# Turned rows kept on chip in the first stage and stored during the routing; half of the normalising on ScalarE; two stages written out

## The edit

The turned rows of all groups stay in one on-chip buffer (64 KB in each partition); ScalarE evacuates into it, and the small product reads it. Their store to xnT_d becomes four transfers of 2 MB issued in the routing, behind the loads that the routing issues; the loads of six weight arrays of the mixer move from the end of the first stage to the same place. Of the four tiles of a group VectorE normalises two and ScalarE two. The loops of the first and of the expert stage become straight code, and with fixed indices the gathers read the token list directly instead of through a copy of four columns.

```diff
@@ the first stage @@
-            r_tokens, r_route = Region("r_tokens", TILES * D_MODEL), Region("r_route", 6144)
+            r_turned, r_tokens, r_route = Region("r_turned", KT * TOKENS), Region("r_tokens", 9480), Region("r_route", 6144)
...
-            a_xT = [r_tiles.take(KT, GROUP * P) for _ in range(2)]
+            turned = r_turned.take(KT, TOKENS)
...
             def quads(eng, quad):
-
-                quad(0)
-                with eng.Fori(1, QUADS - 1) as i:
+                for i in range(QUADS):
                     quad(i)
-                quad(QUADS - 1)
+
+            def group_of(g):
+                return turned[:, :, g * GT:(g + 1) * GT]
...
                     def put(g, b):
                         sp.wait_ge(a_norm, g + 1)
+                        sp.wait_ge(a_half, g + 1)
...
                         dve.wait_ge(a_rstd, g + 1)
+                        after(dve, a_half, g - 1)
...
-                        for t in range(GROUP):
+                        for t in range(GROUP // 2):
                             last = nc.vector.tensor_scalar(a_xn[b][:, t, :], ...)
...
-                    def store(g, b, n):
+                    def normalise(g, b, n):
+                        h = b % 2
+                        act.wait_ge(a_shift, g + 1)
+                        after(act, a_turned, g - AHEAD + 1)
+                        after(act, a_put[b], 16 * n)
+                        for t in range(GROUP // 2, GROUP):
+                            last = nc.scalar.activation(a_xn[b][:, t, :], a_in[b][:, t, :], ACT.Identity, scale=rstd[h][:, t:t + 1], bias=shift[h][:, t:t + 1])
+                        last.then_inc(a_half, 1)
+
+                    def keep(g, b):
                         h = b % 2
                         act.wait_ge(a_turned, g + 1)
-                        after(act, a_stored[h], 16 * n)
-                        after(act, a_small, g - 1)
-                        nc.scalar.activation(a_xT[h], a_T[h][:, :, :], ACT.Copy).then_inc(a_evac, 1)
-                        act.wait_ge(a_evac, g + 1)
-                        act.dma_start(xnT_d[:, :, bass.ds(g * GT, GT)], a_xT[h]).then_inc(a_stored[h], 16)
+                        nc.scalar.activation(group_of(g), a_T[h][:, :, :], ACT.Copy).then_inc(a_evac, 1)
...
                     def quad(i):
                         for b in range(AHEAD):
                             g = AHEAD * i + b
-                            store(g, b, 2 * i + b // 2)
-                            if not (isinstance(i, int) and g == 0):
+                            if g + 1 < GROUPS:
+                                normalise(g + 1, (b + 1) % AHEAD, i + (b + 1) // AHEAD)
+                            keep(g, b)
+                            if g:
                                 copy_small(g - 1, (b - 1) % AHEAD, 2 * i + (b - 1) // 2)
@@ the routing, SyncE, after its own four loads @@
+                    for dst, src in ((col[:, :], cols), (win[:, :, :], w_in), (wl1[:, :, :], w_lora1), (wl2[:, :], w_lora2), (wl2s[:, :], w_lora2s),
+                                     (wout[:, :, :], w_out)):
+                        sp.dma_start(dst, src).then_inc(weights_in, 16)
+                    for n in range(4):
+                        part = slice(n * (TOKENS // 4), (n + 1) * (TOKENS // 4))
+                        sp.dma_start(xnT_d[:, :, part], turned[:, :, part]).then_inc(x_stored, 16)
@@ the expert stage @@
-                    with pool.Fori(0, E_HALF) as i:
+                    for i in range(E_HALF):
                         for b in range(2):
-                            pool.wait_ge(e_turned[b], i)
-                            pool.sem_inc(passed, 1)
-                            nc.gpsimd.tensor_copy(e_tokens[b][:, :], token_of[:, bass.ds((2 * i + b) * GROUP, GROUP)]).then_inc(e_listed[b], 1)
-                            pool.wait_ge(e_listed[b], i + 1)
-                            pool.sem_inc(passed, 1)
+                            after(pool, e_turned[b], i)
                             for t in range(GROUP):
-                                pool.indirect_dma_start(e_in[b][:, t, :], None, xn_d, bass.IndirectOffsetOnAxis(ap=e_tokens[b][:, t:t + 1], axis=0)).then_inc(e_loaded[b], 16)
+                                at = (2 * i + b) * GROUP + t
+                                pool.indirect_dma_start(e_in[b][:, t, :], None, xn_d, bass.IndirectOffsetOnAxis(ap=token_of[:, at:at + 1], axis=0)).then_inc(e_loaded[b], 16)
...
-                    with pe.Fori(0, E_HALF - 1) as i:
+                    for i in range(E_HALF - 1):
...
-                    with act.Fori(0, E_HALF - 1) as i:
+                    for i in range(E_HALF - 1):
...
+                    dve.wait_ge(weights_in, 16 * N_WEIGHTS)
...
-                    with dve.Fori(0, E_HALF) as i:
+                    for i in range(E_HALF):
```

More of the change, by code:

```diff
@@ L161, in prepare @@
             a_read = sem("a_read")
-            a_stored = [sem(f"a_stored{b}") for b in range(2)]
+            a_half = sem("a_half")
+            x_stored = sem("x_stored")
             a_lora, a_lora_stored = sem("a_lora"), [sem(f"a_lora_stored{b}") for b in range(2)]
@@ L201, in _ @@
                     quads(sp, quad)
-                    for dst, src in ((col[:, :], cols), (win[:, :, :], w_in), (wl1[:, :, :], w_lora1), (wl2[:, :], w_lora2), (wl2s[:, :], w_lora2s),
-                                     (wout[:, :, :], w_out)):
-                        sp.dma_start(dst, src).then_inc(weights_in, 16)
                     for b in range(AHEAD):
@@ L209, in _ @@
                         sp.wait_ge(a_put[b], 16 * QUADS)
-                    sp.wait_ge(weights_in, 16 * N_WEIGHTS)
                 @block.vector
@@ L269, in quad @@
                             after(pool, a_norm, g - 1)
+                            after(pool, a_half, g - 1)
                             nc.gpsimd.tensor_tensor(rstd[b % 2][:, :], veps[:, :], k("minushalf")[:, 0:GROUP], ALU.pow).then_inc(a_rstd, 1)
@@ L297, in quad @@
                             g = AHEAD * i + b
-                            store(g, b, 2 * i + b // 2)
-                            if not (isinstance(i, int) and g == 0):
+                            if g + 1 < GROUPS:
+                                normalise(g + 1, (b + 1) % AHEAD, i + (b + 1) // AHEAD)
+                            keep(g, b)
+                            if g:
                                 copy_small(g - 1, (b - 1) % AHEAD, 2 * i + (b - 1) // 2)
+                    normalise(0, 0, 0)
                     quads(act, quad)
@@ L304, in _ @@
                     for b in range(2):
-                        act.wait_ge(a_stored[b], 16 * (GROUPS // 2))
                         act.wait_ge(a_lora_stored[b], 16 * (GROUPS // 2))
@@ L314, in turn @@
                         pe.wait_ge(a_norm, g + 1)
+                        pe.wait_ge(a_half, g + 1)
                         after(pe, a_evac, g - 1)
@@ L325, in small @@
                         for kt in range(KT):
-                            last = nc.tensor.matmul(a_S[h][0:SMALL, :], wsm[:, kt, :], a_xT[h][:, kt, :], start=(kt == 0), stop=(kt == KT - 1))
+                            last = nc.tensor.matmul(a_S[h][0:SMALL, :], wsm[:, kt, :], group_of(g)[:, kt, :], start=(kt == 0), stop=(kt == KT - 1))
                         last.then_inc(a_small, 1)
@@ L351, in _ @@
                     turn_small(GROUPS - 1, AHEAD - 1)
-            r_tokens.again(), r_route.again(), r_expw.again()
+            r_tokens.again(), r_route.again(), r_expw.again(), r_tiles.again()
             logits = r_route.take(TILES, EXPERTS)
@@ L369, in prepare @@
             row_hot = r_tokens.take(TILES * P // 2).bitcast(BF16).rearrange("p (t r) -> p t r", t=TILES)
-            tile_hot = r_tokens.take(TILES, SLOT_TILES)
+            tile_hot = r_tiles.take(TILES, SLOT_TILES)
             id_hot = r_tokens.take(TILES * SLOT_TILES).bitcast(BF16).rearrange("p (n t s) -> p t n s", n=2, t=TILES)
@@ L487, in prepare @@
                 "e_loaded", "e_turned", "e_evac", "e_mm", "e_added", "e_stored"))
-            e_listed = [sem(f"e_listed{b}") for b in range(2)]
-            e_tokens = [wb(f"e_tokens{b}", [P, GROUP], I32) for b in range(2)]
             DT_STEPS = 11
@@ L499, in _ @@
                 def _(sp):
+                    sp.wait_ge(x_stored, 64)
                     sp.wait_ge(da, 4)
@@ L521, in turn @@
                         pe.wait_ge(e_loaded[b], 16 * GROUP * (i + 1))
-                        pe.wait_ge(e_evac[b], i)
+                        after(pe, e_evac[b], i)
                         for t in range(GROUP):
@@ L529, in products @@
                         pe.wait_ge(e_evac[b], i + 1)
-                        pe.wait_ge(e_added[b], GROUP * i)
+                        after(pe, e_added[b], GROUP * i)
                         for t in range(GROUP):
@@ L559, in evacuate @@
                         act.wait_ge(e_turned[b], i + 1)
-                        act.wait_ge(e_mm[b], i)
```

(9 more changed lines are left out.)

## What the kernel has to compute

```python
x = L0_attn_x                                   # (8, 1024, 256): 8192 tokens
xn = _layernorm(x, axis=-1)
x = x + _L0_attn_ref(xn, ...) + _L0_ffn_ref(xn, ...)

def _L0_ffn_ref(x, router_w, router_b, expert_w, expert_b):
    logits = xt @ router_w + router_b           # 8 experts
    probs = softmax(logits); gate = max(probs); idx = argmax(probs)
    e_out = (xt @ expert_w[idx] + expert_b[idx])
    return gate[:, None] * e_out
# _L0_attn_ref: in_proj of xn, a convolution over 4 steps, a scan with complex decays, a gated norm, out_proj
```

## Baseline

| what | us |
|---|---|
| median of 3 runs | 1204.53 |
| the profiled execution's own time | 1203.05 |
| its span in the trace | 1200.5 |
| first instruction of the routing on VectorE (timeline) | 96.36 |
| first instruction of the expert stage on VectorE | 138.16 |
| first instruction of the mixer on VectorE | 268.91 |
| starts of the first three groups of TensorE's turning in the first stage | 16.62, 20.06, 24.46 |
| starts of the expert turnings of groups in the steady part | 204.81, 210.50, 216.28 |
| last two starts of expert turnings | 239.71, 249.09 |
| ScalarE on 128x256 float32 in the mixer, line 1037: 54.6 us for 128 | 0.43 each |

### One profiled run, no edit

How to read it: one execution, slowest core, us unless ns; L and a number is a source line. 1 busy time by engine, 2 the same in 40 slices (tenths; PEclk the granted TensorE clock), 3 DMA queues, 4 the chain that set the end, 5 groups by cost and what they waited for, 6 DMA issues and landing times.

```text
span 1200.5 us, 26160 instructions
## 1 busy us (share of the span) xinstructions
PE 1053.9 (88%) x8826; PEld 821.8 (68%) x8827; DVE 1019.1 (85%) x1870; ACT 834.9 (70%) x1517; POOL 334.1 (28%) x371
## 2 busy tenths in 40 slices
PE   3672289856799999999999999999999999999986
PEld 2341266644588878778878887777788788787764
DVE  5666932234999999999999999999999999999962
ACT  2450211105988888888888888888888888888850
POOL 1211676700122222222232222222322322222231
PEclk9895589986899999999999999999999999999998
DMA  6994045642444454455455544544554455445341
GB/s 230 348 372 151 27 145 179 185 103 70 136 149 150 149 151 148 151 151 159 146 151 151 159 149 145 154 148 152 150 159 147 153 149 159 149 146 158 124 147 33
DMA packets 144270, 185.55 MB, mean 155 GB/s; under 512 B 20142, under 2 KB 101343, under 8 KB 143760
## 3 DMA queue, kind: packets, MB, share of 16 engines
q1 hardware_dynamic: 113520, 138.31, 34.1%
q0 software_dynamic: 15744, 26.23, 10.9%
q10 hardware_dynamic: 14880, 19.40, 4.6%
HBM read 75.99 MB, written 40.63 MB: 97 GB/s over the span
## 4 chain that ended last, share of the span: by engine, by line
DVE 44%; PE 14%; issue 13%; DMA 2%; ACT 1%; DVEq 1%; SPq 1%; POOL 0%; POOLq 0%; ACTq 0%
DVE conv L1145 12%; PE ps L810 4%; DVE att L1231 3%; DVE g L1249 3%; DVE decay L1178 2%; DVE prod L1204 2%; DVE prod L1203 2%; DVE prod L1214 2%; DVE prod L1213 2%; DVE o_tile L1264 2%; DVE phase L1170 2%; PE ps L935 2%; DVE cown L1218 2%; DVE state L1239 1%; DVE lam L1162 1%
## 5 line engine op out<-in xcount | busy, mean ns | idle before, releaser
L810 PE MATMUL ps<-xn_in,win 128*128 128x256 f32 x1152 | 290.2, 394 | 24.4 <-DMA xn_in<-xnT_d 15.7
L810 PEld LDWEIGHTS ps<-xn_in,win 128*128 128x128 f32 x1152 | 214.2, 195 | 55.8 <-issue 13.5
L1145 DVE SCALAR_TENSOR_TENSOR conv<-x_pre,col,conv 128x256 f32<-128x256 f32 x480 | 195.1, 477 | 15.7 <-ACT conv L977 15.6
L1302 POOL TENSOR_TENSOR state_in<-state,cin_s 128x256 f32<-128x256 f32 x56 | 44.9, 803 | 387.9 <-DVE state L1239 387.9
L935 PE MATMUL ps<-wout,g 128*128 128x256 f32 x512 | 124.0, 385 | 4.5 <-DVE o_tile L1264 3.8
L935 PEld LDWEIGHTS ps<-wout,g 128*128 128x128 f32 x512 | 95.3, 192 | 20.9 <-issue 7.8
L1321 POOL TENSOR_TENSOR rms<-ms,cst 128x1 f32<-128x1 f32 x64 | 46.8, 732 | 217.0 <-DVE ms L1256 217.0
L631 DVE TENSOR_TENSOR r_tiles<-ps,r_expw 128x256 f32<-128x256 f32 x72 | 30.6, 424 | 80.3 <-issue 69.2
L922 PEld LDWEIGHTS ps<-att,x_tok 128*64 128x64 f32 x1024 | 54.6, 136 | 49.6 <-issue 30.3
L977 ACT ACTIVATE conv<-ps,col 128x256 f32<-128x256 f32 x160 | 83.6, 571 | 0.0
L1231 DVE TENSOR_TENSOR att<-ps,cst 128x1024 f32<-128x1024 f32 x64 | 77.1, 1205 | 5.9 <-PE ps L895 5.9
(11 more groups left out here) (170 smaller groups left out, 2385.2 us busy)
## 6 DMA issues: line engine op xcount, KB each, us to landing
cin_s<-cin SPq DMA_DIRECT2D x128, 129.0 KB, 2.3
rep<-bc_d SPq DMA_DIRECT2D x128, 128.0 KB
grow_s<-grow SPq DMA_DIRECT2D x128, 128.0 KB, 2.1
bup_s<-bup SPq DMA_DIRECT2D x128, 128.0 KB, 2.0
cown_s<-cown SPq DMA_DIRECT2D x128, 128.0 KB, 2.7
expert_d<-r_tiles ACTq DMA_DIRECT2D x18, 512.0 KB, 3.0
xn_d<-r_tokens SPq DMA_DIRECT2D x16, 512.0 KB, 9.4
xnT_d<-r_tiles ACTq DMA_DIRECT2D x16, 512.0 KB, 7.2
```

Source lines behind the costliest of these rows:

```text
L810: last = nc.tensor.matmul(dst, win[:, kt, n * P:(n + 1) * P], xn_in[b][:, kt, :], start=(kt == 0), stop=(kt == KT - 1))
L1145: nc.vector.scalar_tensor_tensor(conv[:, ct, :], x_pre[b][:, ct, tap:tap + MT], c("conv_w", ct * D_CONV + tap), conv[:, ct, :], ALU.mult, ...
```

## Timing with the edit

Faster: a run takes 3.1% less time than it did.

The changed kernel took 1167.95 us (median of 8 runs, 1166.56 to 1169.25), against 1206.07 us (8 runs, 1202.12 to 1210.48) for the kernel before in the same runs: a ratio of 0.9686, interval 0.967 to 0.9702, or 38 us less. The profiled execution took 1170.56 us, with a span of 1168.8 us.

The account below looks back on a forecast made before the run. Transfers were taken to bound the first stage, ScalarE after the change, and TensorE to limit the expert stage's gain. 17 + 6 = 23 us gained gave 1181 us, 8 times in 10 between 1170 and 1191.

Parts of the forecast that it names:

- 17 forecast: First stage: routing would start at about 79 us instead of 96.4, 17 us gained.
- 6 forecast: Expert stage: 2 us over the stage from a shorter period, the rest from its last turning; 6 us gained.
- a period of 3.6 us: First stage: ScalarE needs 3.1 us a group, with waits about 3.6, for fifteen periods.
- a tail of 8.5: First stage: 8.5 us after first turning at 16.6 us and fifteen periods, before the routing starts.
- the 1.65 MB of the forecast: First stage before the change: data moved per group, as load, two stores and hidden rows.
- the slowest engine afterwards: First stage: ScalarE, with its evacuations and two normalisings of some 0.45 us, 3.1 us a group before waits.
- The fear: Routing: the end of the turned rows' stores and weight loads may delay the first gathers by 1 or 2 us.
- the sum of 5.6 us: Expert stage: TensorE's need per period, 4.2 us products, 1.1 turning and some 0.3 waits.
- the 0.7 us saved on GpSimd: Expert stage: copying the token list and waiting on it, 0.7 us per group, goes away.
- 4 us for writing it out: End of expert stage: last turning 9.4 us after the one before, at the loops' end; 4 us counted there.
- Slower because straight code has to be fetched: Fetching through loaded transfer engines stalls each of 34 groups over 0.7 us: about 1212 us; chance of slower 0.03.
- The mixer gives nothing back: Mixer: unchanged, so it gives back nothing of the 23 us gained before it.

## Looking back

### Why the prediction was right or wrong

The direction was right and the size was not. 1181 us was forecast, 1167.95 measured, a gain of 38 us instead of 23. The main cause of the measured outcome is two removals: the store of the turned rows left a first stage that was bound by transfers, and GpSimd, which paced the expert stage by issuing gathers, lost its loop and its copy. With the store alone put back the kernel took 1186.1 us, 18 us of the gain gone. With GpSimd's loop and copy alone put back it took 1181.5 us on another chip, where the kernel before took 1203.3: some 14 us of the gain gone.

In the traces the gain is 31.7 us: 19.6 in the first stage (17 forecast), 16.5 in the expert stage (6 forecast), and 4.4 us lost in the mixer (nothing forecast). Most of the other 6.4 us of the 38.1 is the distance of the two traced executions from their medians. So the miss is above all in the expert stage.

**The first stage: right, a little small.** The forecast was 17 us from a period of 3.6 us and a tail of 8.5; measured were 19.6 us, 3.49 us (turnings from 16.25 to 68.55 us) and 8.2. (A group moved 1.67 MB before, three transfers of 512 KB and one of 96 KB, not the 1.65 MB of the forecast.) That the transfers were the bound is shown: with the store back in that stage the routing began at 93.5 us instead of 76.7, at 344 GB/s, and VectorE waited 17.2 us for loads. The forecast named ScalarE as the slowest engine afterwards, with 0.45 us for each of its two normalisings; they took 0.54. From 35 to 60 us TensorE, ScalarE and VectorE are each 86 to 91% busy, and which of them sets the period was not tested. With all normalising put back on VectorE the routing began at 80.7 us, 4 us later, and with the loops of the first stage put back at 78.4 us, 1.6 us later. The loads of six weight arrays of the mixer, which left the first stage with the store, were not put back by any run. On the rate, the Trainium skill, "DMA: Bandwidth & Descriptors", section "Specifications", gives a limit of about 358 GB/s of HBM bandwidth for one core, which the same page's section on measured bandwidth takes as the share when both cores of the pair stream. Here one core ran, and its traces pass the figure: 369 GB/s over 25 us in the kernel before, 426 GB/s over 18 us in the routing after.

**The routing: right.** It took 41.84 us after 41.80, with 8.4 MB of stores and the weights in it. The fear that these would hold up the first gathers did not come true: the first turning came 7.6 us after the stage's start, 8.6 before.

**The expert stage: this is the step that failed.** The prediction gave TensorE 4.2 us for products, 1.1 for turning and 0.3 of waits, took the sum of 5.6 us for its floor, and so let the 0.7 us saved on GpSimd win only 0.15 us of a period, 2 us over the rounds. Measured was a period of 4.99 us instead of 5.69, and 11.2 us from the first turning to the last but one (92.98 us before, 81.76 after). Two things were off.

- The floor was read from an engine that another one paced. TensorE's weight unit waited for gathered rows before 13 of 14 turnings from 160 to 240 us of the kernel before, 0.23 to 0.42 us in most rounds, and after the change from 140 to 205 us only twice; here are its waits before and after (for what, total, times, longest):

```profile
PEld ps L525 <- DMA r_tiles<-xn_d,e_tokens: 5.5, 13, 1.3
```

```profile
PEld ps L535 <- DMA r_tiles<-xn_d,token_of: 1.3, 2, 0.8
```

  GpSimd for its part had waited for TensorE 0.9 us in all before. A busy engine that waits a little in each round is not the bound, and its busy time there is no floor. With the loops of TensorE, ScalarE and VectorE put back and GpSimd left straight, TensorE's weight unit went through twelve rounds without one wait for rows, in 5.29 us each; in straight code the ten rounds of the steady part that had no such wait took 4.88 us each. So the floor of 5.6 was some 0.3 us too high even for the loop, and 0.7 too high for straight code, where the gap before a tile's weight loads fell from 0.3 to 0.2 us. The forecast counted nothing for straight code on TensorE.
- The 0.7 us on GpSimd were right as a sum and wrong as to what they were. With the copy alone put back in straight code, GpSimd's period rose only by the copy's 0.19 us, and the kernel took 1170.9 us. With copy and loop, GpSimd's period was 5.72 us and the kernel 1181.5 us. So some 0.55 us per group were the loop. They stand between the copy and the first gather, where the loop has a wait whose count is worked out at run time and one semaphore instruction more; the gathers' own addresses are fixed there. Which of the two costs the time, no run separates.

The parts do not add: the loops of the other three engines (5.29 us), or GpSimd's loop with its copy (5.76 us), are each enough to hold the period above 5.2 us. The change gained the whole because it took both. TensorE, with 4.88 us a round, is now close behind GpSimd's 4.99; by this estimate a faster GpSimd alone would gain some 0.1 us a round. After the change GpSimd's gathers stand back to back, 1.25 us each, and are the pacer:

```profile
196.17 0.95 POOL L526 DMA_INDIRECT r_tiles<-xn_d,token_of  x1 [0.30 <-issue]
197.42 0.94 POOL L526 DMA_INDIRECT r_tiles<-xn_d,token_of  x1 [0.30 <-issue]
198.66 0.95 POOL L526 DMA_INDIRECT r_tiles<-xn_d,token_of  x1 [0.30 <-issue]
199.91 0.95 POOL L526 DMA_INDIRECT r_tiles<-xn_d,token_of  x1 [0.30 <-issue]
201.17 0.94 POOL L526 DMA_INDIRECT r_tiles<-xn_d,token_of  x1 [0.30 <-issue]
```

This is what the Trainium skill, "Perfetto Trace Analysis", section "What 'DMA-bound' means", lists as its second case: the issuing engine's track is solid with DMA slices, and it is the making of descriptors, not the moving of data, that binds. The trace agrees in this: four gathers of 1.25 us are the period of 5.0 us, while the transfers are busy 0.69 of the time from 160 to 180 us. It shows the track not quite solid, 0.95 us of gather and 0.30 us idle for no shown reason, and what GpSimd does inside a gather no run here shows.

**The end of the expert stage: the number came, the reason given is not borne out.** The prediction put the 9.4 us between the last two turnings down to the end of the loops, and counted 4 us for writing it out. The last two turnings stand 6.91 us apart instead of 9.38, and from the last one to the mixer it is 17.9 us instead of 19.8: 4.4 us. But with the loops of TensorE, ScalarE and VectorE put back the last two distances between turnings are 5.48 and 6.70 us, as after the change (5.34 and 6.91). With GpSimd's loop and copy put back they are 7.98 and 7.18, together 15.2 us, near the 15.6 (6.24 and 9.38) of the kernel before. So this part hangs on GpSimd's side, where the last rows came late: TensorE waited 3.9 us for them before and 1.4 after. Why they came late stays open. And the 1.9 us behind the last turning are within the scatter: four kernels with the same expert stage took 17.9 to 19.7 us there. The right number is in part luck.

**Slower because straight code has to be fetched: did not happen.** The prediction gave over 0.7 us of stall in each of 34 groups as the way to end slower, at 1212 us (0.7 us would make 24 us, 1205; 1212 needs 0.9). Both stages ran faster than with their loops put back. Idle times of up to 0.8 us without a shown releaser stand before TensorE's weight loads in the expert stage, but the kernel before has them of the same length, and with the loops put back they reach 1.0 us.

**The mixer gives nothing back: not quite.** Its code is the same, but in the traced pair it took 4.4 us more (936.0 instead of 931.6). The traces of the six kernels that had one part of the change put back lie between, at 932.5 to 934.5 us, so up to 3.5 us of the 4.4 can be scatter between executions of the same mixer. The first 15 us of the mixer, before and after (length, busy time of TensorE, its weight unit, VectorE, ScalarE and GpSimd, granted clock, share of the transfers, GB/s):

```profile
268.91:283.91 15.00, 9.46 (x32) 6.95 (x32) 4.15 (x12) 3.96 (x9) 2.00 (x3) 0.75 0.32 95
```

```profile
232.81:247.81 15.00, 10.32 (x32) 7.94 (x32) 2.85 (x9) 3.96 (x9) 2.00 (x3) 0.67 0.33 95
```

The mean granted clock was 0.75 before and 0.67 after, and the same 32 products took 9.46 and 10.32 us; the first output tile came 76.6 us after the mixer's start before and 78.7 us after. The granted clock changes there between 1.0 (2.4 GHz) and 0.5 (1.2 GHz), and the low stretches fell on other products in the two executions. The later first tile makes 2.1 of the 4.4 us in this one pair. That the clock caused it was not tested by a run of its own, and the rest stays open.

### What to carry to other kernels

Before an engine's busy time is used as a floor, look whether it waits for something in every round, however briefly, and whether another engine waits for nothing: the second is the pacer, and the first may have more room than its busy time shows. Count a hardware loop on the engine that issues gathers as a cost of its own, here 0.55 us for a group of four gathers behind a copied list, and on TensorE some 0.1 us for each tile whose weights are chosen at run time (5.29 against 4.88 us for four tiles). A stage whose transfers are full can hand a store to a later stage of pure compute if on-chip memory holds the data until then; here that stage took 41.84 us with 8.4 MB of stores in it and 41.80 without.

### What the runs showed of the hardware

Waiting for a copy on GpSimd was free ahead of a gather in straight code: 0.27 us idle with the wait, 0.30 us between gathers without one. The four stores of 2 MB ran faster than the mix of the first stage: 426 GB/s over 94 to 112 us, with 410 to 440 GB/s in most slices of about 1 us, against 337 to 369 GB/s over 25 us in the first stage. Whether their size made it, or that they are stores alone with no loads beside them, was not tested.
